# L1 attention of an audio tower: weights regrouped by block transposes and DMA, norm and transposed x made one stage earlier

## The chip, the cores and the metric

The kernel runs on one core of a Trainium2 chip. The metric is the device time of one execution in microseconds (us). Before the change three runs took 5903.63, 5907.17 and 5911.31 us; the median is 5907.17 us. All data is fp32.

## The reference

The model has five parts in a row. The change touches the end of the first and all of the second:

```python
h = tok(x)                          # 128 samples -> h[128 samples, 128 rows, 64]
h = h + l0_attn(layernorm(h))       # L1-distance attention
h = h + l0_ffn(layernorm(h))        # routed layers
h = h + l1_attn(layernorm(h))       # causal attention
h = h + l1_ffn(layernorm(h))        # mixture of experts
```

The tokenise part is two convolutions with pooling, a self-attention over 128 positions and a third convolution. The L1 attention, for each of its 8 heads, is

```python
v = (x @ wqv_w.T + wqv_b).reshape(b, t, 3 * h, d)
q, vf, vb = (v[:, :, :h], v[:, :, h:2 * h], v[:, :, 2 * h:])
k = x[:, :, None, :] * wk[None, None]
a = -sum_w |q[b,s,h,:] - k[b,t,h,:]| / sqrt(w)       # s, t: tokens
a = softmax(concat([a, zeros], axis=1), axis=1)[:, :t]
bf = jnp.einsum('bsdh,bshw->bdhw', a, vf)
bb = jnp.einsum('bdsh,bshw->bdhw', a, vb)
o = (bf + bb).sum(axis=2)
y = o * sigmoid(1.702 * o) @ fanin_w.T + fanin_b
return x + y
```

`x` is the layer norm of `h`. Because `bf` and `bb` contract different indices of `a`, the kernel needs the softmax weights in two layouts: with the query on the partitions and with the key on the partitions.

## The kernel before

The kernel is a row of blocks: `tokenise`, `l1_attention`, the routed layers, the causal attention, the experts. A block ends for all engines before the next begins. In a block every engine has its own instruction list, and semaphores order the engines. `h` stays in SBUF all the time; partition = row, then sample, then feature.

**Tokenise** goes over 16 groups of 8 samples. `run` calls `turn(n, ...)` on each engine; one turn works on three groups at once: the first convolution of group c = n+3 (`first_conv`, `first_pool`), the second of f = n+1, the attention of n, the third convolution of m = n-1. ScalarE writes the result into `h` and raises `done`. SyncE (SP) keeps and reloads the first convolution's result through DRAM (`keep`, `stack`) and loads the input two groups ahead (`load`).

**L1 attention** goes over 64 pairs of samples. `run` calls `steps(prev, this, nxt)`, 32 steps for a pair, and writes its loop body for two pairs. In a step VectorE (DVE, line 862) makes 2 or 3 and ScalarE (ACT, line 918) 1 or 2 of the four tiles |q - k| for four keys, and TensorE (PE, line 948) sums them over the width in 8 products (`quad`, 16 matmul instructions). `tiles` is a ring of four steps, so VectorE and ScalarE can be at most four steps ahead of TensorE. What else a pair needs stands at fixed steps, by the tables `VECTOR_AT`, `SCALAR_AT`, `TENSOR_AT` and `BANK_AT`. The keys come in four banks of 32. For bank b, at step `BANK_AT[stage] + 8 * b` (over 31 means the next pair's steps): the softmax (`terms`, `exp`, `total`, `inverse`, `norm`), then `turn`: TensorE transposes the four 128x128 blocks of the weights (line 960), and `keep`: ScalarE copies them from PSUM to `aS` (line 892). The other layout, `eT`, goes through DRAM: SP stores `a` to `l1_bounce` (`spill`, line 645, four DMAs of 64 KB) and loads 256 KB back (line 647). `attend`, at step 17 of the next pair, multiplies `aS` (line 1008) and `eT` (line 1012) by the values.

The norm of the next pair is also made inside these steps: VectorE's `layer_norm` (lines 803 to 825), one power on GpSimd (POOL, line 99), two transposes on TensorE (`make_x`, line 968) and VectorE's `take_x` (lines 728, 729), all for `xT` and `nxh` (x times -0.5), which the tiles and `make_q` (line 978) read.

```python
VECTOR_AT = dict(terms=5, v0=7, v1=9, sum=10, centre=11, square=12, sumsq=13, norm=16, keep=17, x=21, gate=22, q=29,
                 add=31)
TENSOR_AT = dict(v=1, terms=1, attend=17, x=17, fan=25, q=25)
BANK_AT = dict(terms=12, exp=13, total=14, inverse=15, norm=16, turn=17, keep=22)
```

## Time and profile before

| | us |
|---|---|
| median of three runs | 5907.17 |
| the profiled execution | 5921.37 |
| its span | 5919.6 |
| tokenise, until its last write of h | 0 to 321 |
| first tiles of L1 attention start | 352 |
| last product of L1 attention's quads ends | 4647 |
| L1 attention's last write of h | 4665 |
| the rest (routed, causal, experts) | 4669 to 5920 |

Over the whole span TensorE is busy 94%, VectorE 89%, ScalarE 86% and GpSimd 4%; in L1 attention alone the first three stand closer to the full time than that. Times in the rows are microseconds from the start of the span. "Busy" leaves out waits, register instructions and the issue of DMAs. A timeline row merges neighbours of one kind (x4 is four instructions), and what stands in brackets behind it is the idle time before it and what ended it. PEclk is TensorE's granted clock as a share of full speed, and DMA the busy share of 16 DMA engines.

### The profile page before, as it was taken

Reading aid. Unit: us, or ns where it says so; the run is one execution under the profiler, and the core shown is the slowest. Engines: PE = TensorE matmul, PEld = TensorE weight load, DVE = VectorE, ACT = ScalarE, POOL = GpSimd, SP = SyncE. Lnnn points to the kernel's source line nnn. Section 1 sums busy time; section 2 is a strip of 40 time slices with the busy share of each in tenths; the row PEclk is TensorE's granted clock in tenths of the full one; section 3 lists DMA queues with packets and bytes.
Section 4 is the critical chain, followed back from the end, with each engine's and each line's share of the span. In section 5 each row is a group of like instructions: output and inputs, shape, how many; then the busy total and the mean of one; then the engine's idle time right before and its main releaser. Section 6 shows DMA issues by size and latency. Waiting matters only on the chain. (4 is left out here: it accounts for less than half of the span.)

```text
span 5919.6 us, 134736 instructions
## 1 busy us (share of the span) xinstructions
PE 5556.4 (94%) x51266; PEld 2341.8 (40%) x51286; DVE 5287.8 (89%) x9225; ACT 5068.0 (86%) x7407; POOL 216.1 (4%) x210
## 2 busy tenths in 40 slices
PE   7979999999999999999999999999999778899878
PEld 3533333333333333333333333333333456666633
DVE  4679999999999999999999999999999669999877
ACT  2569999999999999999999999999999559999944
POOL 0000000000000000000000000000000120000011
PEclk9989999999999999999999999999999889999989
DMA  7601111111111111111111111111111100000000
GB/s 135 102 15 34 34 33 31 32 33 33 34 31 32 34 33 33 32 32 33 33 34 31 32 34 33 33 31 32 33 33 33 43 0 1 0 0 0 1 12 18
DMA packets 196653, 184.54 MB, mean 31 GB/s; under 512 B 43475, under 2 KB 176595, under 8 KB 186579
## 3 DMA queue, kind: packets, MB, share of 16 engines
q1 hardware_dynamic: 196178, 177.06, 12.8%
q8 instruction: 438, 7.18, 0.5%
q14 instruction: 37, 0.30, 0.0%
HBM read 101.45 MB, written 75.51 MB: 30 GB/s over the span
## 5 line engine op out<-in xcount | busy, mean ns | idle before, releaser
L918 ACT ACTIVATE l_tiles<-l_qs,l_nxh 128x1024 f32<-128x1024 f32 x3584 | 3786.2, 1143 | 264.2 <-PE banks L948 232.6
L948 PE MATMUL banks<-l_tiles,l_window 128*32 128x512 f32 x32768 | 3605.4, 594 | 74.3 <-DVE l_tiles L862 50.4
L862 DVE TENSOR_SCALAR l_tiles<-l_qs,l_xT 128x1024 f32<-128x1024 f32 x4608 | 3193.7, 749 | 140.4 <-PE banks L948 131.3
L948 PEld LDWEIGHTS banks<-l_tiles,l_window 128*32 128x32 f32 x32768 | 1018.4, 110 | 2468.7 <-issue 2240.3
L1426 ACT ACTIVATE ca_pr<-ca_sc,ca_nmax 128x128 f32<-128x128 f32 x1024 | 398.5, 401 | 4.7 <-DVE ca_nmax L1396 4.7
L99 POOL TENSOR_TENSOR l_ln_rstd<-l_ln_var,l_ln_minus_half 128x2 f32<-128x2 f32 x64 | 81.1, 1266 | 4135.6 <-DVE l_ln_var L815 4135.6
L765 DVE SCALAR_TENSOR_TENSOR banks<-banks,l_xterm,l_terms 128x128 f32<-128x128 f32 x768 | 223.4, 354 | 4.4 <-PE banks L948 4.4
L1426 ACT ACTIVATION_READ_ACCUMULATOR ca_pr<-ca_sc,ca_nmax 128x1 f32 x1024 | 205.8, 201 | 0.0
L1491 PE MATMUL banks<-caw_ident,ca_pr 128*128 128x128 f32 x1024 | 139.9, 280 | 61.7 <-DVE ca_pr L1377 61.7
L960 PEld LDWEIGHTS banks<-l1w_ident,l_a 128*128 128x128 f32 x1024 | 107.6, 141 | 216.5 <-issue 213.8
L883 ACT ACTIVATE l_a<-banks 128x512 f32<-128x512 f32 x256 | 150.4, 588 | 42.5 <-DVE banks L765 42.5
L783 DVE TENSOR_TENSOR l_a<-l_a,l_den 128x512 f32<-128x512 f32 x256 | 175.6, 686 | 0.0
L772 DVE TENSOR_REDUCE l_den<-l_a 128x4 f32<-128x516 f32 x256 | 174.9, 683 | 0.7 <-ACT l_a L883 0.7
L960 PE MATMUL banks<-l1w_ident,l_a 128*128 128x128 f32 x1024 | 168.0, 287 | 1.9 <-DVE l_a L783 1.9
L1377 DVE SCALAR_TENSOR_TENSOR ca_pr<-ca_pr,caw_later,ca_tot 128x1024 f32<-128x1024 f32 x128 | 164.5, 1285 | 4.5
L1396 DVE TENSOR_REDUCE ca_nmax<-ca_sc 128x8 f32<-128x1024 f32 x128 | 156.2, 1220 | 4.4
L1393 DVE TENSOR_TENSOR ca_sc<-banks,caw_mask 128x1024 f32<-128x1024 f32 x128 | 156.0, 1219 | 3.3 <-PE banks L1483 2.4
L1539 PE MATMUL banks<-ca_prT,ca_v 128*64 128x128 f32 x2048 | 138.6, 277 | 20.8 <-ACT ca_prT L1449 20.8
L1506 PE MATMUL banks<-ca_xT,caw_wqk 64*128 64x256 f32 x1024 | 149.8, 412 | 7.9 <-DVE ca_k L1399 4.5
L756 DVE TENSOR_TENSOR l_v<-banks,l1w_bv 128x1024 f32<-128x1024 f32 x128 | 154.5, 1207 | 0.0
L892 ACT ACTIVATE l_aS<-banks 128x512 f32<-128x512 f32 x256 | 148.1, 578 | 3.1 <-PE banks L960 3.1
L1483 PEld LDWEIGHTS banks<-ca_k,ca_q 64*128 64x128 f32 x2048 | 130.7, 189 | 42.0 <-issue 41.6
(271 smaller groups left out, 4735.0 us busy)
## 6 DMA issues: line engine op xcount, KB each, us to landing
l_bounce<-l_a SPq DMA_DIRECT2D x1024, 64.0 KB, 2.0
l_eT<-l_bounce SPq DMA_DIRECT2D x256, 256.0 KB, 3.1
tok_taps<-tok_bounce SPq DMA_DIRECT2D x96, 128.0 KB, 7.1
tok_xin<-in_x_rows_dram SPq DMA_DIRECT2D x64, 128.0 KB, 4.9
tok_bounce<-tok_h SPq DMA_DIRECT2D x16, 257.0 KB, 4.2
out_dram<-h SPq DMA_DIRECT2D x16, 256.0 KB, 2.6
tok_xin<-in_x_rows_dram SPq DMA_DIRECT2D x32, 127.9 KB, 5.6
rtw_wr<-in_rt_wr_dram SPq DMA_DIRECT2D x1, 2064.0 KB
```

The costliest lines, as they stand in the source:

```text
L756: nc.vector.tensor_tensor(v[:, b, :], PS[:, 4 + 2 * b:6 + 2 * b, :].rearrange("p a c -> p (a c)"), bv[:], ALU.add).then_inc(s.v, 1)
L765: nc.vector.scalar_tensor_tensor(out=logits, in0=logits, scalar=xterm[:, bank, c:c + 1], in1=terms[:, c // 2], op0=ALU.subtract, op1=ALU.add)\
L772: nc.vector.tensor_reduce(den[:, slot, :], a[:, slot, :, 0:T + 1], AX.X, ALU.add).then_inc(s.total, 1)
L783: nc.vector.tensor_tensor(e, e, spread(den[:, slot, :], 2, T), ALU.mult).then_inc(s.norm, 1)
L862: nc.vector.tensor_scalar(tiles[:, m, c, :], qs[:, j, :], xT[:, j, 0, key:key + 1], 0.0, ALU.subtract, ALU.max).then_inc(s.tile_vector, 1)
L918: nc.scalar.activation(tiles[:, m, c, :], qs[:, j, :], ACT.Abs, scale=0.5, bias=nxh[:, j, key:key + 1]).then_inc(s.tile_scalar, 1)
L948: mm = nc.tensor.matmul(PS[32 * c:32 * c + 32, bank % 2, :], window[:, hh, BANK_QUADS - 1 - kq:BANK_QUADS - 1 - kq + 32], tiles[:, m, :, h ...
L960: mm = nc.tensor.transpose(PS[:, 2, c * T:(c + 1) * T], a[:, slot, c, 0:T], ident[:])
L1377: nc.vector.scalar_tensor_tensor(out=pr[:, e], in0=pr[:, e], scalar=later[:, 0:1], in1=spread(tot[:, e], 2, TOK), op0=ALU.mult, op1=ALU.mult)\
L1393: nc.vector.tensor_tensor(sc[:, e], PS[:, 2:4, :].rearrange("p a (h t) -> p (a h) t", t=TOK), spread(mask[:], 1, HEADS), ALU.add).then_inc ...
L1396: nc.vector.tensor_reduce(nmax[:, e], sc[:, e], AX.X, ALU.max, negate=True).then_inc(s.nmax, 1)
L1426: last = nc.scalar.activation(pr[:, e, c, :], sc[:, e, c, :], ACT.Exp, bias=nmax[:, e, c:c + 1], accum_out=tot[:, e, c:c + 1])
```

## The change

1. In L1 attention the four TensorE transposes per bank and ScalarE's copy are gone. VectorE's new `turn` transposes each 32x32 block of the bank's weights from `a` into `aT` with one instruction, at the step (17 + 8b) at which TensorE did. SP's new `regroup` stores `aT` to DRAM (`l1_by_query`, four DMAs of 64 KB for each bank), behind the same bank's `spill`, and one DMA of 1 MB for each pair loads `aS` back, once the pair's 16 stores have landed. `aS` has another layout inside a partition: `attend` now reads runs of 8 elements, 128 elements per product as before.
2. `layer_norm`, `make_x` and `take_x` leave L1 attention. Each tokenise turn does the norm of group l = n-2 as a whole: VectorE five passes over 128x512 elements and one small one, ScalarE the square, GpSimd the power, TensorE four transposes at the turn's end, ScalarE two copies out of PSUM (x and -0.5 x). SP stores them to DRAM (`l1_x`, `l1_half`: three DMAs, 640 KB per group), five groups behind. There is one more turn at the end, and the block now waits for the last stores.
3. In L1 attention SP's `fetch` loads `xT` and `nxh` of the next pair, three DMAs of 64 KB, after `v_psum` of the pair before.

```diff
@@ tokenise, SyncE
+                def store(n, j):
+                    pairs = bass.ds(n * GP, GP)
+                    by_row = x_dram[pairs].rearrange("g p t -> p g t")
+                    sp.dma_start(by_row[0:P], xT[:, j, 0]).then_inc(stored[j], 16)
+                    sp.dma_start(by_row[P:P + D], xT[0:D, j, 0]).then_inc(stored[j], 16)
+                    sp.dma_start(half_dram[pairs].rearrange("g p t -> p g t"), xT[:, j, 1]).then_inc(stored[j], 16)
...
+                    if store_last:
+                        sp.wait_ge(s.xT, n - BEHIND + 1)
+                        store(n - BEHIND, 1 - j)
...
+                for j in range(2):
+                    sp.wait_ge(stored[j], 24 * GROUPS)
@@ tokenise, VectorE's turn
+                    if there(l):
+                        mine = h[:, bass.ds(l * GROUP, GROUP), :]
+                        dve.wait_ge(s.done, l + 1)
+                        nc.vector.tensor_reduce(ln.sum[:], mine, AX.X, ALU.add).then_inc(s.ln_sum, 1)
+                        dve.wait_ge(s.ln_sum, l + 1)
+                        nc.vector.scalar_tensor_tensor(out=ln.xc[:], in0=spread(ln.sum[:], 2, D), scalar=-1.0 / D, in1=mine,
+                                                       op0=ALU.mult, op1=ALU.add).then_inc(s.ln_centred, 1)
                     first_pool(0)
...
                     first_pool(1)
+                    if there(l):
+                        dve.wait_ge(s.ln_squared, l + 1)
+                        nc.vector.tensor_reduce(ln.var[:], ln.sq[:], AX.X, ALU.add).then_inc(s.ln_sumsq, 1)
+                        dve.wait_ge(s.ln_sumsq, l + 1)
+                        nc.vector.tensor_scalar(ln.var[:], ln.var[:], 1.0 / D, EPS, ALU.mult, ALU.add).then_inc(s.ln_var, 1)
...
+                    if there(l):
+                        dve.wait_ge(s.x_psum, l)
+                        layer_norm_end(dve, nc, l, ln, s)
+                        dve.wait_ge(s.ln_done, l + 1)
+                        nc.vector.tensor_tensor(mine, mine, ln.xn[:], ALU.add).then_inc(s.xres, 1)
                     first_pool(3)
@@ tokenise, TensorE's turn, at its end
+                    if there(l):
+                        pe.wait_ge(s.ln_done, l + 1)
...
+                        for g in range(GP):
+                            mm = nc.tensor.transpose(PS[:, 4, g * TOK:(g + 1) * TOK],
+                                                     ln.xn[:, 2 * g:2 * g + 2, :].rearrange("p b w -> p (b w)"), ident[:])
+                        mm.then_inc(s.x_psum, 1)
@@ l1_attention, SyncE
+                def fetch(n, j):
+                    sp.dma_start(xT[:, j, 0], x_dram[bass.ds(n, 1), 0:P, :].rearrange("a p t -> (a p) t")).then_inc(x_in[j], 16)
...
+                def regroup(n, j, bank):
+                    g, slot = BANKS * n + bank, bank % 2
+                    sp.wait_ge(s.turned, g + 1)
+                    rows = by_query[j].rearrange("(a r) k i x -> r a k i x", r=32)
+                    for i in range(HEADS // HP):
+                        sp.dma_start(rows[:, :, bank, i, :], aT[32 * i:32 * i + 32, slot]).then_inc(s.blocks, 16)
+                def pair(n, j, last=False):
+                    if not last:
+                        sp.wait_ge(s.v_psum, n)
+                        fetch(n + 1, 1 - j)
                     for bank in range(BANKS):
                         spill(n, j, bank)
+                        regroup(n, j, bank)
+                    sp.wait_ge(s.blocks, 16 * BANKS * QUADS * (n + 1))
+                    sp.dma_start(aS[:, j].rearrange("p k i c a b q -> p (k i c a b q)"),
+                                 by_query[j].rearrange("t k i x -> t (k i x)")).then_inc(s.aS, 16)
@@ l1_attention, VectorE
+                def turn(n, bank):
+                    g, slot = BANKS * n + bank, bank % 2
+                    dve.wait_ge(s.norm, g + 1)
+                    dve.wait_ge(s.blocks, count(16 * QUADS * (g - 1)))
+                    nc.vector.transpose(aT[:, slot].rearrange("p a (c k) -> p c a k", c=QUADS),
+                                        a[:, slot, :, 0:T].rearrange("p c (a r) -> p c a r", r=32)).then_inc(s.turned, 1)
@@ l1_attention, TensorE: turn and make_x are gone
-                    for c in range(QUADS):
-                        mm = nc.tensor.transpose(PS[:, 2, c * T:(c + 1) * T], a[:, slot, c, 0:T], ident[:])
-                    mm.then_inc(s.aT_psum, 1)
...
-                    pe.wait_ge(s.aS, BANKS * (n + 1))
+                    pe.wait_ge(s.aS, 16 * (n + 1))
...
-                                             aS[:, j, 2 * hh + b, :], start=(hh == 0), stop=False)
+                                             aS[:, j, :, hh // HP, :, hh % HP, b, :], start=(hh == 0), stop=False)
```

VectorE, L1 attention's loop body, around the first bank's `norm` (l_a with l_den) of a pair. Before:

```order
L783 TENSOR_TENSOR l_a<-l_a,l_den 128x4x128
L859 REGISTER_ALU
L862 TENSOR_SCALAR l_tiles<-l_qs,l_xT 128x1024 x2
L825 TENSOR_TENSOR h<-h,l_xn 128x128
L862 TENSOR_SCALAR l_tiles<-l_qs,l_xT 128x1024 x8
```

After:

```order
L868 TENSOR_TENSOR l_a<-l_a,l_den 128x4x128
L924 REGISTER_ALU
L927 TENSOR_SCALAR l_tiles<-l_qs,l_xT 128x1024 x2
L873 ISA
L874 STREAM_TRANSPOSE l_aT<-l_a 128x4x4x32
L927 TENSOR_SCALAR l_tiles<-l_qs,l_xT 128x1024 x8
```

The block transpose stands one step behind the norm of each of the four banks, with two tiles between them; the pieces of the layer norm are gone.

SyncE, L1 attention's loop body, one bank. Before:

```order
L645 DMA l_bounce<-l_a 16x8x128 x4
L646 REGISTER_ALU
L647 DMA l_eT<-l_bounce 32x2048
L641 REGISTER_ALU
L645 DMA l_bounce<-l_a 16x8x128 x4
```

After, the last bank of a pair and the start of the next:

```order
L714 DMA l_bounce<-l_a 16x8x128 x4
L715 REGISTER_ALU
L716 DMA l_eT<-l_bounce 32x2048
L730 DMA l_by_query<-l_aT 32x4x128 x4
L739 REGISTER_ALU
L740 DMA l_aS<-l_by_query 128x2048
L720 ISA
L720 DMA l_xT<-l_x 128x128
```

`regroup` stands behind the load of `eT`, and the load of `aS` and the `fetch` behind the pair's last `regroup`.

VectorE, the tokenise turn, from the softmax's normalisation (`tok_prob`) to the turn's end. Before:

```order
L320 RECIPROCAL tok_total<-tok_total 128x8
L322 TENSOR_TENSOR tok_prob<-tok_prob,tok_total 128x1024
L291 TENSOR_REDUCE tok_h1raw<-banks 128x64 x2
L300 TENSOR_REDUCE tok_h2raw<-banks 128x128 x2
L291 TENSOR_REDUCE tok_h1raw<-banks 128x64 x2
```

After:

```order
L360 TENSOR_TENSOR tok_prob<-tok_prob,tok_total 128x1024 [waits tok_recip]
L94 TENSOR_TENSOR tok_ln_xn<-tok_ln_xc,tok_ln_rstd 128x512 [waits tok_ln_root,tok_x_psum]
L366 TENSOR_TENSOR h<-h,tok_ln_xn 128x512 [waits tok_ln_done]
L313 REGISTER_ALU
L317 TENSOR_REDUCE tok_h1raw<-banks 128x64 [waits tok_conv1_0]
L317 TENSOR_REDUCE tok_h1raw<-banks 128x64 [waits tok_conv1_1]
...
L332 TENSOR_REDUCE tok_ln_sum<-h 128x8 [waits tok_done]
L334 SCALAR_TENSOR_TENSOR tok_ln_xc<-tok_ln_sum,h 128x512 [waits tok_ln_sum]
L317 TENSOR_REDUCE tok_h1raw<-banks 128x64 [waits tok_h1,tok_conv1_0]
```

Two passes now stand ahead of the turn's last `first_pool` and two ahead of the next turn's first.

## Rows read from the trace of the kernel before

**Rows 1.** Stretches, us: busy of each engine (instructions), PEclk, DMA share, GB/s.

```profile
160.00:200.00 40.00, 38.94 (x288) 20.46 (x288) 28.85 (x44) 19.90 (x58) 0.00 (x0) 1.00 0.86 127
1500.00:3000.00 1500.00, 1473.47 (x14268) 525.39 (x14260) 1419.87 (x2591) 1400.72 (x1451) 29.32 (x23) 1.00 0.13 33
```

**Rows 2.** Timeline of GpSimd in L1 attention: start, length, engine, line, what.

```profile
1514.75 1.27 POOL L99 TENSOR_TENSOR l_ln_rstd<-l_ln_var,l_ln_minus_half 128x2 f32<-128x2 f32 x1 [66.91 <-DVE l_ln_var L815]
...
1649.08 1.27 POOL L99 TENSOR_TENSOR l_ln_rstd<-l_ln_var,l_ln_minus_half 128x2 f32<-128x2 f32 x1 [66.70 <-DVE l_ln_var L815]
```

**Rows 3.** Groups by line, 1500 to 3000 us: busy us, mean ns, idle before.

```profile
L948 PE MATMUL banks<-l_tiles,l_window 128*32 128x512 f32 x11448 | 1259.1, 594 | 26.5 <-DVE l_tiles L862 18.0 <-ACT l_tiles L918 8.4
...
L783 DVE TENSOR_TENSOR l_a<-l_a,l_den 128x512 f32<-128x512 f32 x90 | 61.8, 686 | 0.0
...
L960 PE MATMUL banks<-l1w_ident,l_a 128*128 128x128 f32 x356 | 58.4, 287 | 0.0
...
L892 ACT ACTIVATE l_aS<-banks 128x512 f32<-128x512 f32 x90 | 52.0, 578 | 0.0
...
L728 DVE COPY l_xT<-banks 128x256 f32<-128x256 f32 x22 | 9.3, 422 | 0.0
...
L803 DVE TENSOR_REDUCE l_ln_sum<-h 128x2 f32 x23 | 6.5, 282 | 0.0
```

**Rows 4.** Timeline of L1 attention: one TensorE and one VectorE neighbourhood.

```profile
402.99 0.66 PE L960 MATMUL banks<-l1w_ident,l_a 128*128 128x128 f32 x4
403.57 1.10 PE L978 MATMUL banks<-l_xT,l1w_wq 64*64 64x128 f32 x32
...
500.65 0.28 DVE L803 TENSOR_REDUCE l_ln_sum<-h 128x2 f32<-128x128 f32 x1
...
500.84 1.41 DVE L862 TENSOR_SCALAR l_tiles<-l_qs,l_xT 128x1024 f32<-128x1024 f32 x2
```

**Rows 5.** Timeline: last bank's norm, its DMAs, and the pair's attend.

```profile
1569.47 0.69 DVE L783 TENSOR_TENSOR l_a<-l_a,l_den 128x512 f32<-128x512 f32 x1
1570.18 3.22 SPq L645 DMA_DIRECT2D l_bounce<-l_a  x4
1574.88 0.31 SPq L647 DMA_DIRECT2D l_eT<-l_bounce  x1
...
1591.68 1.97 PE L1008 MATMUL banks<-l_aS,l_v 128*64 128x128 f32 x32
```

**Rows 6.** DMA issues: count, KB each, us from issue to landing.

```profile
l_bounce<-l_a SPq DMA_DIRECT2D x1024, 64.0 KB, 2.0
...
exw_select_f<-in_ex_select_dram SPq DMA_DIRECT2D x1, 1024.0 KB, 6.6
```

**Rows 7.** Timeline of tokenise: one steady turn.

```profile
160.53 1.23 DVE L322 TENSOR_TENSOR tok_prob<-tok_prob,tok_total 128x1024 f32<-128x1024 f32 x1
...
175.04 1.23 DVE L322 TENSOR_TENSOR tok_prob<-tok_prob,tok_total 128x1024 f32<-128x1024 f32 x1
...
176.18 1.28 DVE L291 TENSOR_REDUCE tok_h1raw<-banks 128x64 f32<-128x512 f32 x2
...
177.67 1.13 PE L403 MATMUL banks<-tok_xin,tok_w 48*128 48x512 f32 x4
```

**Rows 8.** Timeline of the routed layers: GpSimd's power for 8 samples.

```profile
4678.54 1.64 POOL L99 TENSOR_TENSOR rt_ln_rstd<-rt_ln_var,rt_ln_minus_half 128x8 f32<-128x8 f32 x1 [9.43 <-DVE rt_ln_var L89]
```

**Rows 9.** Timeline: L1 attention before its first pair.

```profile
344.93 0.28 DVE L803 TENSOR_REDUCE l_ln_sum<-h 128x2 f32<-128x128 f32 x1
...
349.11 1.98 PE L978 MATMUL banks<-l_xT,l1w_wq 64*64 64x128 f32 x32 [0.71 <-DVE l_nxh L729]
```

**Rows 10.** Timeline: L1 attention's last pair.

```profile
4651.47 2.45 SPq L645 DMA_DIRECT2D l_bounce<-l_a  x4
...
4655.40 0.31 SPq L647 DMA_DIRECT2D l_eT<-l_bounce  x1
4658.56 3.32 PE L1008 MATMUL banks<-l_aS,l_v 128*64 128x128 f32 x32 [6.41 <-DMA l_eT<-l_bounce]
```

More of the change, by code:

```diff
@@ L115, with tokenise @@
 WIDE = L1_LEN + 2
-def tokenise(nc, A, h, PS, early):
+def tokenise(nc, A, h, PS, early, x_dram, half_dram):
     with ExitStack() as ctx:
@@ L161, in tokenise @@
         h3 = p.sb("h3", [P, GP, L2_LEN + 2])
-        s = p.sems("weights half_set veps root scale rows folded shift0 shift merged edges_a edges_b warm "
-                   "h1 h2 qk_psum q k e_half e v_psum v nmax exp recip norm pT probT out h3 c3 done bounced taps")
+        ln = layer_norm_buffers(p, GROUP)
+        xT = p.sb("xT", [P, 2, 2, GP, TOK])
+        s = p.sems(LN_SEMS + "weights veps root scale rows folded shift0 shift merged edges_a edges_b warm "
+                   "h1 h2 qk_psum q k e_half e v_psum v nmax exp recip norm pT probT out h3 c3 done bounced taps x_psum xT xres")
         bounce = nc.dram_tensor("tok_bounce", [2, P, WIDE], F32, kind="Internal").ap()
+        stored = [p.sem(f"stored{j}") for j in range(2)]
         x_in = [p.sem(f"x_in{j}") for j in range(2)]
@@ L508 @@
 THREE_AT = (1, 3)
-VECTOR_AT = dict(terms=5, v0=7, v1=9, sum=10, centre=11, square=12, sumsq=13, norm=16, keep=17, x=21, gate=22, q=29,
-                 add=31)
+VECTOR_AT = dict(terms=5, v0=7, v1=9, gate=22, q=29, add=31)
 SCALAR_AT = dict(gate=21)
-TENSOR_AT = dict(v=1, terms=1, attend=17, x=17, fan=25, q=25)
-BANK_AT = dict(terms=12, exp=13, total=14, inverse=15, norm=16, turn=17, keep=22)
+TENSOR_AT = dict(v=1, terms=1, attend=17, fan=25, q=25)
+BANK_AT = dict(terms=12, exp=13, total=14, inverse=15, norm=16, turn=17)
 def vector_keys(at):
@@ L841, in step @@
                         normalise(due[0], bank)
-                    if nxt and at == VECTOR_AT['x']:
-                        take_x(*nxt)
+                    due, bank = bank_due('turn', at, prev, this)
+                    if due:
+                        turn(due[0], bank)
                     if nxt and at == VECTOR_AT['q']:
@@ L903, in step @@
                         exponentials(due[0], bank)
-                    due, bank = bank_due('keep', at, prev, this)
-                    if due:
-                        keep(due[0], due[1], bank)
                     if prev and at == SCALAR_AT['gate']:
@@ L1021, in step @@
                 def step(at, prev, this, nxt):
-                    due, bank = bank_due('turn', at, prev, this)
-                    if nxt and at == TENSOR_AT['q']:
-                        pe.wait_ge(s.x, nxt[0] + 1)
-                    if due:
-                        turn(due[0], bank)
                     if prev and at == TENSOR_AT['v']:
```

164 lines of the change are left out of this document (70 added, 94 removed).

## The prediction

> **What bounds the kernel now.** I read the busy times by stretch first, then the groups by line, the timeline of a steady stretch, and last the edges of the two stages the change touches. L1 attention is 4300 us of 5920, and 64 equal pairs. Over 1500 to 3000 us TensorE is busy 1473.5 of 1500 us, VectorE 1419.9, ScalarE 1400.7, at full granted clock, 2.4 GHz [rows 1]. The loop body has two pairs and comes round in 1649.08 - 1514.75 = 134.33 us [rows 2], so a pair takes 67.17 us, and 1500 us hold 22.33 pairs. Per pair: TensorE 66.0 us busy, VectorE 63.6, ScalarE 62.7. TensorE is the bound, with only 1.2 us of a pair idle, put down to waits for tiles [rows 3]; VectorE is 2.4 us of work behind it. So what TensorE sheds is gained only until VectorE takes over. In tokenise TensorE is also the bound, 38.9 of 40 us, with VectorE at 28.9 and the DMA engines 86% busy [rows 1].
>
> **L1 attention, the steady pair.** TensorE loses four times four transposes. They are 0.66 us long, but the next instruction starts 0.58 us after their first [rows 4]: 4 x 0.58 = 2.3 us. `make_x` is two more transposes, half of such a four: 0.3 us. TensorE: 66.0 - 2.6 = 63.4. ScalarE loses four copies of 0.578 us [rows 3]: 62.7 - 2.3 = 60.4, so it is out of the question as a bound.
>
> VectorE loses ten instructions of the norm and `take_x`, from the 0.17 us kind to the copy of 0.42 us; L803 with 0.282 us is typical, and L728 is the longest [rows 3]. Most stand among others, where a 0.28 us instruction delays the next by only 0.19 [rows 4]. Together 2.0 us (2.8 by their lengths). It gains four block transposes over 128x512 elements. No row of before has one. The nearest is the normalisation of the same tile, 128x512 from SBUF to SBUF, 0.686 us [rows 3], or 0.60 from start to start by the same 0.09 of overlap. From below the bound is half of that; from above twice the length, 1.37 us, if fp32 goes through at half the rate. I take 0.60, since every 128x512 pass that moves each element once has about that length: 2.4 us. VectorE: 63.6 - 2.0 + 2.4 = 64.0 us.
>
> So VectorE becomes the bound, with TensorE 0.6 us behind. Two engines that near each other cost each other more waits, but the ring of four steps lets VectorE run on while TensorE does its lumps (values, attend, q). Before, 1.2 us were lost over the busiest engine; I take 0.9 now, between 0 and 2: a pair of 64.9 us. That is 67.17 - 64.9 = 2.27 us less, times 64 = **-145 us**. Ends: 64.0 gives -203; 66.0 gives -75.
>
> **The new road of the weights.** `attend` needs `aS` at step 17, and the last bank's norm is at step 8. Before, from that norm at 1569.47 to the attend at 1591.68 are 22.2 us, and the load of `eT` is issued at 1574.88 [rows 5]. Behind it stand four issues of 64 KB (2.45 us [rows 10]), their landing (2.0) and the 1 MB load, for which the nearest row is another 1 MB load, 6.6 us [rows 6]: 1575.2 + 2.45 + 2.0 + 6.6 = 1586.3, 5.4 us before it is needed. If VectorE no longer runs as far ahead of TensorE, 2 to 3 us of that go. It is hidden, by the nine steps between norm and attend; were that cover gone, each us would cost 64. What is queued on SP behind the aS wait is the `fetch` of the next pair (needed only at step 25) and the next bank's spill (due at step 16): neither late. VectorE's wait for `blocks` is for stores two banks old. `attend` reading in runs of 8: I count nothing, since TensorE's operand has the same number of columns.
>
> **Tokenise, the steady turn.** A turn is 175.04 - 160.53 = 14.51 us [rows 7]. TensorE gets four transposes, 0.58 us: the least. VectorE gets five passes of 0.6 to 0.7 us and a small one, 3.2 to 3.6 us, and has about 4 us idle (28.9 busy of 40 [rows 1]). But two of the passes stand behind the normalisation and before `first_pool(3)`, which ends at 177.46, while TensorE's next `first_conv` waits for it and starts at 177.67 [rows 7]: 0.2 us of slack against 1.3. Two more stand before the next `first_pool(0)`. I take 1.6 us a turn, over 11 turns with all work: **+18**. In the four turns after, without first convolution, the chain is softmax, transposes, copy; 1.3 us of passes and 0.6 of transposes come before the next turn's transposes: 1.8 x 4 = **+7**. Range of both: +9 to +55. ScalarE's square and two copies, 1.9 us a turn, lie in its idle half [rows 1].
>
> The stores add 640 KB a turn. By L1 attention's share (0.13 of 67.2 us for 2 MB, [rows 1]) that is 2.8 us of all 16 engines, on 0.86 x 14.5 = 12.5: 15.3 us of 16.1. It fits, barely.
>
> **The edges.** The additional turn is a chain with nothing beside it: five passes 3.5, a small one 0.2, the square 0.7, GpSimd's power for 8 samples 1.6 [rows 8], transposes 1.0, two copies 1.2, eight hand-overs 0.8, and the last stores 4.0 (their issue 1.4, landing 2.6): **+13**. L1 attention's prologue loses what lies between 344.93 and 349.11 [rows 9]: **-4**; the first fetch lies under the folding of the weights. At the last pair the attend starts at 4658.56, 3.2 us after the issue of the last `eT` [rows 10]. Now 0.3 + 2.45 + 2.0 + 6.6 us pass from that issue: 4666.8, **+8**.
>
> **Sum.** -145 + 18 + 7 + 13 - 4 + 8 = -103 us. The profiled execution took 5921.4 us, 14 more than the median; it would take 5818. On the median of 5907.2 that is **5804 us**.
>
> **A rule against it.** [rows 3] show TensorE's four transposes at 0.66 us for 512 columns, against my 0.69 for VectorE. The Trainium skill (VectorE: DVE Perf Modes, The three transpose paths and Rules for kernel authors) gives VectorE's transpose of 128x128 in bf16 as 311 ns and sends full 128x128 transposes to TensorE where PSUM will do as the destination. Four times 311 ns would be 1.24 us a bank, an estimate from that page, and VectorE would stand at 66.6 us instead of 64.0. No row of before shows which holds.
>
> **Rivals.** (A) The block transpose of fp32 runs at half rate, 1.37 us, 1.28 from start to start. VectorE: 63.6 - 2.0 + 5.1 = 66.7, with 0.5 of waits 67.2: nothing gained in the pairs, and the +42 of stages and edges remain: 5949 us, slower. It decides from about 1.1 us a transpose. For it: two bytes or four may matter in a transpose, and no row excludes it. Against: a pass of the same size over the same tile in fp32 costs 0.686 us [rows 3], with arithmetic in it. (B) The weights come late. If the 1 MB load with its 128 destinations takes 12 us, beside instruction loads and on a tighter lead, TensorE waits 2 to 3 us in each pair: about 5960 us. Against it speaks the slack of 5.4 us. (C) Tokenise becomes bound by its DMAs: the share of 0.86 leaves 2 us a turn, and the additional 640 KB go in pieces of 512 bytes. At 19 us a turn instead of 16.1, +3 x 13 = +39: 5843 us. (D) It does not do what it says: TensorE's transposes were no cost, because VectorE and ScalarE set the pace anyway through the ring, and the pair stays at 66.5: -43 + 42: no change. Against it: TensorE's idle time is only 1.2 us.
>
> **How the numbers follow.** The forecast, between 5746 (pair at 64.0) and 5880 (pair at 66.0 with a worse tokenise), has a chance of 0.66; C 0.10; A 0.12; B 0.06; D 0.06. The range of 8 in 10 takes the forecast, C, and a little of D: 5746 to 5892. A measurement of this kernel tells 0.2% (12 us) from no change. Faster by more: 0.66 + 0.10 + 0.04 = 0.80; within: 0.06; slower: 0.14.
>
> **What would show it.** In the profile after: VectorE's transpose of 128x512 at 0.69 us (A: above 1.1); VectorE busy over 64 us a pair and the busiest, TensorE at 63.4, a period of about 129.8 us for two pairs; attend with no wait for the load of `aS` (B: a wait there in every pair); a turn of tokenise at 16.1 us, and TensorE's `first_conv` waiting for `first_pool` (C: waits for taps or input in its place); L1 attention starting some 30 us later. I am wrong if the pair is over 66.2 us, or if tokenise grows by over 60.

## The result and the profile after

| | before | changed |
|---|---|---|
| median, us | 5908.5 (5903.6 to 5911.3, 4 runs) | 5835.3 (5834.1 to 5836.5, 4 runs) |
| profiled execution, us (its span) | 5921.4 (5919.6) | 5834.1 (5832.1) |

The ratio is 0.9877, with a 95% interval of 0.9860 to 0.9894: 73 us faster, where 103 were forecast. The two profiled spans lie 87.5 us apart, since that of before is 13 us over its median of four runs (14 over the three of the table ahead of the prediction) and that of after is not.

The same two stretches of the changed kernel (tokenise, then L1 attention), against [rows 1]; columns as there:

```profile
160.00:200.00 40.00, 36.21 (x272) 19.67 (x268) 35.32 (x57) 22.55 (x62) 3.27 (x2) 1.00 0.96 162
1500.00:3000.00 1500.00, 1466.91 (x14254) 497.57 (x14258) 1453.93 (x2522) 1395.06 (x1398) 0.00 (x0) 1.00 0.25 69
```

To turn these into a pair I need its length in the same stretch. `gate_tanh` runs once a pair, and its row (ScalarE: count, shortest/median/longest ns, first to last start) gives (3026.2 - 1519.8) / 23 = 65.50 us. The second row, ScalarE's tiles from the first to the last, spans all 64 pairs: 4553.1 - 374.0 = 4179.1 us, 65.30 a pair.

```profile
L950 ACT ACTIVATE l_sig<-banks x24: 254/262/268, 1519.8 to 3026.2; 128x128 f32<-128x128 f32 x24
...
L967 ACT ACTIVATE l_tiles<-l_qs,l_nxh x3584: 1127/1135/1157, 374.0 to 4553.1; 128x1024 f32<-128x1024 f32 x200
```

The same two rows of the kernel before, its line numbers:

```profile
L898 ACT ACTIVATE l_sig<-banks x23: 263/274/287, 1529.2 to 3009.1; 128x128 f32<-128x128 f32 x23
...
L918 ACT ACTIVATE l_tiles<-l_qs,l_nxh x3584: 1128/1142/1182, 352.5 to 4643.4; 128x1024 f32<-128x1024 f32 x200
```

They give 67.27 us in that stretch and 4290.9 us for the stage. So a pair went from 67.27 to 65.50 us, the stage lost 111.8 us. Per pair TensorE is busy 64.0 us now (1466.9 x 65.50 / 1500), VectorE 63.5, ScalarE 60.9. The three are closer than before and more is lost over the busiest: 1.5 us instead of 1.2.

Groups by line of the changed kernel, 1500 to 3000 us (L997 the products of the tiles, L1040 the half of `attend` that reads `aS`, L874 the block transpose), against [rows 3]:

```profile
L997 PE MATMUL banks<-l_tiles,l_window 128*32 128x512 f32 x11724 | 1296.0, 594 | 33.4 <-DVE l_tiles L927 18.8 <-ACT l_tiles L967 13.3
...
L874 DVE STREAM_TRANSPOSE l_aT<-l_a 128x512 f32<-128x512 f32 x91 | 64.0, 704 | 0.0
...
L1040 PE MATMUL banks<-l_aS,l_v 128*64 128x128 f32 x736 | 45.3, 276 | 0.0
```

The transpose costs 0.704 us for a bank, and `attend`'s products never waited (0.0): the road of the weights over DRAM is hidden in every steady pair. In one pair the 1 MB load is issued at 1633.79 us, lands after 4.8 us (the median of all 64), and `attend` starts at 1646.24, so 7.6 us are left. What the waits say (engine, waiting line, releaser: us in total, times, longest), 1500 to 3000 us:

```profile
PEld banks L997 <- ACT l_tiles L967: 117.7, 203, 1.4
ACT l_a L944 <- DVE banks L850: 55.6, 46, 2.0
ACT l_tiles L967 <- PE banks L997: 49.3, 80, 1.3
```

Of the kernel before, the same first two waits:

```profile
PEld banks L948 <- ACT l_tiles L918: 71.0, 157, 1.1
...
ACT l_a L883 <- DVE banks L765: 14.6, 23, 0.6
```

ScalarE's exponential (L944) now waits 2.4 us a pair for VectorE to add the terms to the logits (L850), before 0.7, and TensorE's weight loads wait more for ScalarE's tiles (117.7 us instead of 71.0; its products wait 13.3 us for them, before 8.4, and 18.8 for VectorE's, before 18.0). Two places of the timeline of the changed kernel show such waits:

```profile
1504.25 0.60 ACT L944 ACTIVATE l_a<-banks 128x512 f32<-128x512 f32 x1 [1.80 <-DVE banks L850]
...
1644.39 1.92 PE L997 MATMUL banks<-l_tiles,l_window 128*32 128x512 f32 x16 [0.23 <-ACT l_tiles L967]
```

A turn of tokenise, timeline of the changed kernel (L360 the softmax's last product, L94 and L366 the norm's end and the addition to `h`, L317 `first_pool`, L457 `first_conv`), against [rows 7]:

```profile
158.73 1.23 DVE L360 TENSOR_TENSOR tok_prob<-tok_prob,tok_total 128x1024 f32<-128x1024 f32 x1
159.87 0.68 DVE L94 TENSOR_TENSOR tok_ln_xn<-tok_ln_xc,tok_ln_rstd 128x512 f32<-128x512 f32 x1
160.59 0.69 DVE L366 TENSOR_TENSOR h<-h,tok_ln_xn 128x512 f32 x1
161.20 1.28 DVE L317 TENSOR_REDUCE tok_h1raw<-banks 128x64 f32<-128x512 f32 x2
...
162.63 1.13 PE L457 MATMUL banks<-tok_xin,tok_w 48*128 48x512 f32 x4 [0.49 <-DVE tok_h1raw L317]
...
174.41 0.20 DVE L358 RECIPROCAL tok_total<-tok_total 128x8 f32<-128x8 f32 x1 [0.57 <-ACT tok_prob L415]
174.65 1.23 DVE L360 TENSOR_TENSOR tok_prob<-tok_prob,tok_total 128x1024 f32<-128x1024 f32 x1
```

15.92 us instead of 14.51. `first_conv` waits for `first_pool`, which stands behind the two new passes. The last turns have no first convolution. From 305 to 335 us TensorE's granted clock is 0.50 (1.2 GHz), after 15 us in which it was busy for 10.6; the kernel before has such stretches too, from 280 to 295 and from 310 us on. The same 16 products of the third convolution in a steady turn and there:

```profile
172.18 2.10 PE L538 MATMUL banks<-tok_h,tok_w 64*128 64x256 f32 x16
...
315.77 3.79 PE L538 MATMUL banks<-tok_h,tok_w 64*128 64x256 f32 x16
```

The end of the stage, with the additional turn (L422 the last write of `h`, L430 the last copy, L241 the last store, L720 L1's first load):

```profile
332.79 0.84 ACT L422 ACTIVATE h<-banks,tok_shift 128x256 f32<-128x256 f32 x2 [6.19 <-PE banks L538]
...
341.63 0.59 ACT L430 ACTIVATE tok_xT<-banks 128x512 f32<-128x512 f32 x1
...
343.32 0.62 SPq L241 DMA_DIRECT2D l_half<-tok_xT  x1
349.86 0.37 SPq L720 DMA_DIRECT2D l_xT<-l_x  x1
```

And the last pair of L1 attention, against [rows 10]:

```profile
4565.61 0.32 SPq L716 DMA_DIRECT2D l_eT<-l_bounce  x1
4565.98 1.86 SPq L730 DMA_DIRECT2D l_by_query<-l_aT  x4
4569.57 0.34 SPq L740 DMA_DIRECT2D l_aS<-l_by_query  x1
4574.47 3.20 PEld L1040 LDWEIGHTS banks<-l_aS,l_v 128*64 128x64 f32 x32 [15.96 <-DMA l_aS<-l_by_query]
```

Here alone `attend` waits for `aS`, 8.9 us after the issue of the last `eT`; before it was 3.2 us. The load of 1 MB took 4.9 us to land.

### The profile page after: what moved, and what is told of

It is laid out like the page before. It is cut to its first block and busy times, and to the rows that moved or that the text cites. A ratio compares the mean times of both kernels' runs of the same rounds, so it can differ in the third digit from the quotient of the medians.

```text
span 5832.1 us, 133464 instructions
## 1 busy us (share of the span) xinstructions
PE 5428.1 (93%) x50178; PEld 2225.8 (38%) x50198; DVE 5331.3 (91%) x8937; ACT 4971.3 (85%) x7199; POOL 161.0 (3%) x162
## 5 line engine op out<-in xcount | busy, mean ns | idle before, releaser
L997 PE MATMUL banks<-l_tiles,l_window 128*32 128x512 f32 x32768 | 3622.6, 594 | 92.6 <-DVE l_tiles L927 49.5
L997 PEld LDWEIGHTS banks<-l_tiles,l_window 128*32 128x32 f32 x32768 | 1016.5, 110 | 2553.7 <-issue 2197.4
L944 ACT ACTIVATE l_a<-banks 128x512 f32<-128x512 f32 x256 | 150.3, 587 | 149.3 <-DVE banks L850 149.3
L850 DVE SCALAR_TENSOR_TENSOR banks<-banks,l_xterm,l_terms 128x128 f32<-128x128 f32 x768 | 222.5, 350 | 3.2 <-PE banks L997 3.2
L1518 PE MATMUL banks<-caw_ident,ca_pr 128*128 128x128 f32 x1024 | 139.9, 280 | 61.2 <-DVE ca_pr L1404 61.2
L874 DVE STREAM_TRANSPOSE l_aT<-l_a 128x512 f32<-128x512 f32 x256 | 180.1, 703 | 0.1
L1510 PE MATMUL banks<-ca_k,ca_q 64*128 64x128 f32 x2048 | 143.9, 280 | 0.8 <-issue 0.8
L1518 PEld LDWEIGHTS banks<-caw_ident,ca_pr 128*128 128x128 f32 x1024 | 109.6, 141 | 84.3 <-DVE ca_pr L1404 80.6
L1040 PE MATMUL banks<-l_aS,l_v 128*64 128x128 f32 x2048 | 127.4, 278 | 15.1 <-DMA l_aS<-l_by_query 15.1
```

The source lines that it names most:

```text
L850: nc.vector.scalar_tensor_tensor(out=logits, in0=logits, scalar=xterm[:, bank, c:c + 1], in1=terms[:, c // 2], op0=ALU.subtract, op1=ALU.add)\
L874: nc.vector.transpose(aT[:, slot].rearrange("p a (c k) -> p c a k", c=QUADS), a[:, slot, :, 0:T].rearrange("p c (a r) -> p c a r", r=32)). ...
L997: mm = nc.tensor.matmul(PS[32 * c:32 * c + 32, bank % 2, :], window[:, hh, BANK_QUADS - 1 - kq:BANK_QUADS - 1 - kq + 32], tiles[:, m, :, h ...
L1510: mm = nc.tensor.matmul(PS[:, 2 + a, hp * TOK:(hp + 1) * TOK], q[rows, kslot, hp, kb % 2, kb // 2, :], k[rows, kslot, hp, kb % 2, kb // 2, ...
L1518: mm = nc.tensor.transpose(PS[:, 4 + c // 4, (c % 4) * TOK:(c % 4 + 1) * TOK], pr[:, b % 2, c, :], ident[:])
```

## The experiments

The question was why a pair did not come down to 64.9 us. Theory A: the pair goes by the busiest engine plus what the ring of four lets through, and VectorE, not TensorE, took the rest of the gain. Theory B: VectorE's work hides, and what TensorE kept (changing from one group of matmuls to the next) is the rest. One table first. The ratio is to runs of the kernel before taken together with each kernel, whose median went from 5908.5 to 5915.4 us, so kernels are compared by ratios. Each row is read as above (pair by the `gate_tanh` rows, busy times per pair by the 1500 us stretch, stage by ScalarE's first and last tile, "exp waits" the total of the wait of the exponential for the addition of the terms in the 1500 us, a dash where it is not among those listed):

| kernel | median, us | ratio to before [95%] | pair | TensorE | VectorE | ScalarE | stage | exp waits |
|---|---|---|---|---|---|---|---|---|
| before | 5908.5 | 1 | 67.27 | 66.1 | 63.7 | 62.8 | 4290.9 | 14.6 |
| changed | 5835.3 | 0.9877 [0.9860, 0.9894] | 65.50 | 64.0 | 63.5 | 60.9 | 4179.1 | 55.6 |
| e1 weights only | 5855.1 | 0.9908 [0.9892, 0.9925] | 66.18 | 64.6 | 65.5 | 61.0 | 4225.7 | 53.6 |
| e2 norm only | 5881.5 | 0.9953 [0.9936, 0.9969] | 66.28 | 65.6 | 61.5 | 62.7 | 4230.9 | - |
| e3b two transposes | 5893.9 | 0.9974 [0.9964, 0.9985] | 66.41 | 64.1 | 65.8 | 60.9 | 4239.5 | 71.7 |
| e4 one block | 5763.6 | 0.9751 [0.9734, 0.9767] | 64.29 | 63.4 | 61.6 | 60.8 | 4106.7 | 14.1 |
| e5 three at 3, 5 | 5805.9 | 0.9817 [0.9801, 0.9834] | 65.05 | 63.9 | 63.5 | 61.1 | 4151.7 | 33.8 |
| e10 three at 2, 5 | 5808.5 | 0.9823 [0.9806, 0.9839] | 65.03 | 63.9 | 63.5 | 61.1 | 4150.7 | 27.2 |
| e6 three at 3 | 5809.1 | 0.9826 [0.9809, 0.9842] | 64.98 | 63.8 | 61.1 | 64.5 | 4155.3 | - |
| e11 three at 5 | 5799.4 | 0.9813 [0.9797, 0.9830] | 64.81 | 63.7 | 61.2 | 64.5 | 4144.9 | - |
| e7 transpose later | 5843.5 | 0.9880 [0.9864, 0.9897] | 65.60 | 64.3 | 63.6 | 60.9 | 4187.0 | 57.9 |
| e9 halved by GpSimd | 5832.7 | 0.9858 [0.9842, 0.9875] | 65.49 | 64.0 | 63.6 | 60.9 | 4179.8 | 53.8 |
| e12 norm ahead | 5818.3 | 0.9839 [0.9823, 0.9856] | 65.47 | 64.0 | 63.5 | 60.9 | 4179.0 | 51.0 |
| e13 three edits | 5785.0 | 0.9789 [0.9775, 0.9802] | 64.79 | 63.7 | 61.4 | 64.6 | 4144.2 | - |

### The two halves

**Weights alone.** The kernel before with the block transposes and the road over DRAM (TensorE's `turn` and ScalarE's `keep` go); the norm stays in L1.

```diff
@@ BANK_AT
-    ..., norm=16, turn=17, keep=22)
+    ..., norm=16, turn=17)
@@ VectorE's step, behind normalise
+                    due, bank = bank_due('turn', at, prev, this)
+                    if due:
+                        turn(due[0], bank)
```

> The kernel before with one half of the change alone: the block transposes on VectorE and the weights' road over DRAM; the norm and the transposes of x stay in L1, the tokenise stage is the one of before. VectorE's busy time per pair becomes 63.6 + 4 x 0.70 = 66.4 us, TensorE's about 64.4. Theory A (a pair is set by the busiest engine plus what the ring of four lets through): VectorE is now the bound, a pair takes 66.6 to 67.6 us where it took 67.17, so -35 to +30 us for the stage, and with the last pair's longer tail (+6) the whole stands at 5875 to 5945 us. Rival B (what counts is TensorE's own path, and VectorE's work hides beside it): a pair falls by the 1.6 us that it fell by with the whole change, to 65.6, and the time is about 5908 - 100 + 6 = 5814 us.

**Norm alone.** The changed kernel with `turn` on TensorE and `keep` on ScalarE as before, `regroup` and the load of `aS` out.

> The changed kernel with the other half alone: norm and transposed x come out of the tokenise stage and are loaded from DRAM, but the weights are turned on TensorE and copied by ScalarE as in the kernel before. Theory A: VectorE's busy time per pair is 63.6 - 2.9 = 60.7 us, TensorE's 64.1 + 4 x 0.5 = 66, so TensorE sets the pair at 66.2 to 67.0 us: -10 to -60 us in the stage against +35 us for the longer tokenise stage and its edges, in all 5880 to 5930 us. Neither half is then worth anything alone. Rival B (VectorE plays no part): no gain in the pair at all beyond the two transposes of make_x (0.3 us a pair, -20 us): 5920 to 5935 us.

Stretch of 1500 to 3000 us of weights alone:

```profile
1500.00:3000.00 1500.00, 1464.30 (x14168) 494.78 (x14168) 1484.19 (x2720) 1383.22 (x1385) 28.09 (x22) 1.00 0.24 65
```

Of norm alone:

```profile
1500.00:3000.00 1500.00, 1485.06 (x14444) 533.81 (x14444) 1391.86 (x2397) 1418.10 (x1472) 0.00 (x0) 1.00 0.13 36
```

Weights alone took 0.92% off, norm alone 0.47%. In the stage they took 65.2 us (4290.9 - 4225.7) and 60.0 us off, the whole change 111.8: nearly their sum of 125. Weights alone came out below both the 5875 to 5945 us of Theory A and its pair of 66.6 to 67.6, and B's 65.6 us for the pair fell too. Norm alone lies in Theory A's ranges (5881.5 us, a pair of 66.28), but its interval excludes 1, so that neither half is worth anything by itself is wrong for both. In each half one engine stands at the top, VectorE with 65.5 us in the first and TensorE with 65.6 in the second, and the pair is that plus 0.7 us. I had VectorE at 66.4 in the first because I added the lengths of the instructions. Four transposes displace 4 x 0.62, not 4 x 0.70 (from one to the next instruction of VectorE it is 0.08 less than its length), and its 72 tiles a pair take 743 instead of 749 ns each, for a reason that no run shows. Together that is some 0.75 of the 0.9 us.

### More and less of VectorE

**Two transposes a bank**, the second into a buffer nobody reads (ScalarE's next exponential into the same `a` waits for the second one):

```diff
@@ turn
+                    dve.wait_ge(s.again, g)
+                    nc.vector.transpose(aX[:].rearrange("p a (c k) -> p c a k", c=QUADS),
+                                        a[:, slot, :, 0:T].rearrange("p c (a r) -> p c a r", r=32)).then_inc(s.again, 1)
```

> The changed kernel with the block transpose made twice a bank (the second one into a scratch buffer that nobody reads): +0.70 us of VectorE four times a pair, 66.35 us busy. Theory A (VectorE is already behind TensorE in the steps where these lie): the pair rises by at least 1.5 us of the 2.8, to 67.1 to 68.3 us, the time by 95 to 175 us to 5930 to 6010 us. Rival B (the pair has 2.0 us of VectorE idle time, which takes the first 2.0 us of it): +0.8 us a pair, +50 us, about 5885 us.

**One block of sixteen.** This leaves out 15 of the 16 blocks; the buffer is zeroed once, and `attend` multiplies zeros there, with the same instructions:

```diff
@@ turn
-                    nc.vector.transpose(aT[:, slot].rearrange("p a (c k) -> p c a k", c=QUADS),
-                                        a[:, slot, :, 0:T].rearrange("p c (a r) -> p c a r", r=32)).then_inc(s.turned, 1)
+                    nc.vector.transpose(aT[:, slot, 0, 0:32], a[:, slot, 0, 0:32]).then_inc(s.turned, 1)
```

> The changed kernel with one 32 x 32 block of the 16 of a bank transposed, the rest of the buffer left at zero: this part of the computation is left out, and the products with these weights are then of wrong values, with the same instructions elsewhere. It takes about 0.6 us off VectorE four times a pair (61.1 us busy). Theory A (part of TensorE's gain was lost to waits for VectorE's tiles in steps 1 to 12): the pair falls by 0.3 to 0.8 us, to 64.8 to 65.3 us, the time by 20 to 50 us to about 5785 to 5815 us. Rival B (what is missing of the forecast is the cost of switching between groups of matmuls, which stays on TensorE): the pair stays within 0.15 us of 65.55, the time within 10 us of 5835.

With one block, the stretch, the transpose's group and the waits:

```profile
1500.00:3000.00 1500.00, 1480.34 (x14552) 513.87 (x14556) 1438.24 (x2568) 1419.47 (x1425) 0.00 (x0) 1.00 0.25 70
```

```profile
L875 DVE STREAM_TRANSPOSE l_aT<-l_a 128x32 f32<-128x32 f32 x93 | 18.9, 203 | 0.0
```

```profile
PEld banks L997 <- ACT l_tiles L967: 71.5, 185, 0.8
...
ACT l_a L944 <- DVE banks L851: 14.1, 23, 0.6
```

With two transposes:

```profile
1500.00:3000.00 1500.00, 1447.29 (x14052) 491.21 (x14048) 1487.04 (x2576) 1374.51 (x1377) 0.00 (x0) 1.00 0.25 68
```

Taking 0.5 us off each transpose (1.9 us a pair of VectorE's busy time) took 1.21 us off the pair and 72 us off the kernel (5763.6 against 5835.3; in the stage alone 4179.1 - 4106.7 = 72.4); B, with a change of 10 us at most, is refuted. TensorE was relieved of no work and is busy 63.4 us a pair in it, the very number of the prediction; the 0.6 us more in the changed kernel stand in the same products, which follow each other at 110.5 ns instead of 109.4 (1296.0 us for 11724 and 1304.3 us for 11924), and a pair has 512 of them. The exponential's wait fell from 55.6 to 14.1 us, the level of before, and the wait of TensorE's weight loads for ScalarE's tiles from 117.7 to 71.5. The gain is larger than I expected (0.3 to 0.8 us a pair).

Adding a second transpose costs 0.91 us a pair, for 2.3 us more of VectorE: close to Rival B's 0.8, below Theory A's 1.5. VectorE's work is neither hidden nor paid in full. With the first transposes 0.65 us are paid for each us (1.21 of 1.85), with the second 0.39 (0.91 of 2.34).

### The place of the work

**Three tiles at steps 3 and 5** instead of 1 and 3 of each bank, and **at 2 and 5**:

```diff
-THREE_AT = (1, 3)
+THREE_AT = (3, 5)
```

For 2 and 5 the table is `(2, 5)`, and the line that sums `own_key` over these steps follows it.

> The changed kernel with VectorE's two steps of three tiles moved from steps 1 and 3 of each bank to 3 and 5, away from the step in which the block transpose now lies. No work is added or taken away. Theory A1 (what is lost against TensorE's own 63.4 us is VectorE falling behind in the steps next to its bank work): the pair falls from 65.55 to 64.9 to 65.4 us, the time by 10 to 40 us to 5795 to 5825 us. Rival (the loss goes by VectorE's total of 63.5 us and not by its places): the same within 10 us of 5835. A rise would say that the later steps, with the addition of the terms (three operations, 0.87 us) at step 4, are the tighter ones.

> The changed kernel with VectorE's two steps of three tiles at 2 and 5 of each bank: apart from both the transpose (step 1) and the addition of the terms (step 4), so that VectorE's steps 0 to 7 have 1.9, 2.0, 2.0, 1.3, 2.1, 2.0, 1.9 and 1.4 us of work by the rows of the changed kernel, and ScalarE, which makes one tile in step 5, has its exponential (0.6 us) there. If evenness decides, the pair is at or below the 65.05 us of steps 3 and 5: 64.7 to 65.05 us, 5785 to 5806 us. If only ScalarE's relief in step 5 made the gain there, it is the same as steps 3 and 5: 5800 to 5810 us.

With 3 and 5, stretch and waits:

```profile
1500.00:3000.00 1500.00, 1473.82 (x14354) 501.87 (x14348) 1464.19 (x2537) 1408.90 (x1408) 0.00 (x0) 1.00 0.26 69
```

```profile
ACT l_a L944 <- DVE banks L850: 33.8, 34, 1.4
```

No engine's work changed (VectorE 63.5 and TensorE 63.9 us a pair), and the pair fell by 0.45 us, the kernel by 0.6% (ratio 0.9817 against 0.9877). What Theory A1 says of places holds. The evenness that I argued for 2 and 5 is worth nothing more; both have step 5 in common, in which ScalarE has its exponential and makes one tile instead of two.

**The transpose one step later** (`turn=18`), in a step of two tiles:

> The changed kernel with the block transpose one step later in VectorE's order, in a step with two tiles instead of three. Theory A1 (local lateness decides): the pair falls by 0.1 to 0.4 us, 5808 to 5829 us; the weights come 1.8 us later, which their slack bears. Rival (only the total decides): within 8 us of 5835.

0.9880, as the changed kernel: moving the transpose by this one step changes nothing. What is left is the link that the waits name, VectorE late at the addition of the terms (step 4), the exponential behind it at step 5 in ScalarE's order, and ScalarE's tiles behind that. The wait of the exponential orders the kernels that share all their work (57.9, 55.6, 33.8, 27.2 us for pairs of 65.60, 65.50, 65.05, 65.03). That the order is also the cause is not shown; an exponential one step later would test it and was not tried. The last link speaks against so simple a chain: the wait of TensorE's weight loads for ScalarE's tiles is 125.6 us with steps 3 and 5 and 134.6 with 2 and 5, more than the 117.7 of the changed kernel, and yet these pairs are shorter.

**One step of three tiles**, at 3 (`(3,)`) and at 5: four tiles a pair go from VectorE to ScalarE.

```diff
-THREE_AT = (1, 3)
+THREE_AT = (5,)
```

> The changed kernel with one step of three tiles a bank instead of two: four tiles a pair go from VectorE (-4 x 0.66 = -2.6, to 60.9 us busy) to ScalarE (+4 x 1.05 = +4.2, to 65.2 us). By the theory that a pair takes the busiest engine plus 0.6 to 0.8 us where one engine stands alone at the top, ScalarE sets 65.8 to 66.0 us a pair: 5845 to 5865 us. Rival (ScalarE, with few steps of its own beside its tiles, keeps up at its busy time, and VectorE's relief shows as in the run with one block): 65.2 us or less, 5815 us or less.

> The changed kernel with one step of three tiles a bank, in step 5, where ScalarE has the exponential and the tanh. With the one step at 3 the pair took 64.98 us with ScalarE at 64.5 us busy. If the place matters for ScalarE as it did for VectorE, the pair falls to 64.6 to 64.9 us (5785 to 5804 us); if ScalarE's total alone sets it, it stays at 65.0 us within 0.1 (5803 to 5815 us).

At 3, the stretch:

```profile
1500.00:3000.00 1500.00, 1472.13 (x14362) 502.43 (x14358) 1410.46 (x2449) 1489.55 (x1502) 0.00 (x0) 1.00 0.26 70
```

ScalarE goes to the top with 64.5 us, and yet the pair is 64.98, only 0.4 us over it; I expected 65.8 to 66.0. At step 5 it is 64.81, 0.3 over it. The rival of the expectation (65.2 us or less, 5815 us or less) holds. In both, the exponential's wait for VectorE is gone from the list of waits; that this is why ScalarE does well at the top is not shown. The two kernels' intervals overlap; the stage (4155.3 against 4144.9 us) leans to step 5. Nor do the ratios tell step 5 alone from steps 3 and 5 (0.9813 and 0.9817); only the pair does, 64.81 against 65.05 us.

### Tokenise

**The third store out**, and with it ScalarE's copy of minus half of x; L1 makes it on GpSimd from the loaded x:

```diff
@@ store
-                    sp.dma_start(half_dram[pairs].rearrange("g p t -> p g t"), xT[:, j, 1]).then_inc(stored[j], 16)
@@ L1 attention, GpSimd
+                def halve(n, j):
+                    pool.wait_ge(x_in[j], x_loads(n, j))
+                    nc.gpsimd.tensor_tensor(nxh[:, j], xT[:, j, 0], less[:], ALU.mult).then_inc(s.halved, 1)
```

> The changed kernel without the third store of the tokenise stage (minus half of the transposed x): ScalarE makes one copy a turn fewer (0.59 us) and 256 KB a turn fewer are written, and L1 makes the values from the loaded x on GpSimd, which is idle there. Theory: a tokenise turn is set by the exchange between TensorE's convolutions and VectorE's pools, not by the DMA engines at 0.96 busy: it stays at 15.9 us within 0.15, the last stores land 1 to 2 us sooner, the L1 pair stays at 65.55; in all 5825 to 5835 us. Rival C of the prediction in a weaker form (the transfers do press on the turn): the turn falls to 15.4 us or less, 5815 to 5828 us. If GpSimd's product disturbs VectorE or comes late for ScalarE's first tile, the pair rises instead.

**The norm's end ahead of the reciprocal** in VectorE's order:

```diff
@@ tokenise, VectorE's turn
                     second_pool(0)
+                    if there(l):
+                        dve.wait_ge(s.x_psum, l)
+                        layer_norm_end(dve, nc, l, ln, s)
+                        dve.wait_ge(s.ln_done, l + 1)
+                        nc.vector.tensor_tensor(mine, mine, ln.xn[:], ALU.add).then_inc(s.xres, 1)
                     if there(n):
                         dve.wait_ge(s.exp, n + 1)
...
-                    if there(l):
...
                     first_pool(3)
```

> The changed kernel with the norm's last multiplication and the addition to h (0.65 us each) put ahead of the reciprocal of the softmax sums in VectorE's order of the tokenise stage, where VectorE waits 0.57 us a turn for ScalarE's exponentials. Theory (the turn is set by VectorE's row of work, which the convolutions wait for): the turn falls from 15.92 to 15.2 to 15.5 us, the time by 6 to 12 us over some 15 turns, to 5823 to 5829 us. Rival (the turn is set by the road of the attention, sums to probabilities to their transposes, which now starts 0.7 us later): the turn stays or rises by up to 0.7 us, 5835 to 5845 us.

The reciprocal runs once a turn; its rows (count, ns, first to last start) in the changed kernel, without the third store, and with the norm's end ahead:

```profile
L358 DVE RECIPROCAL tok_total<-tok_total x15: 202/203/204, 96.1 to 320.1; 128x8 f32<-128x8 f32 x15
```

```profile
L357 DVE RECIPROCAL tok_total<-tok_total x15: 203/203/204, 99.9 to 323.8; 128x8 f32<-128x8 f32 x15
```

```profile
L363 DVE RECIPROCAL tok_total<-tok_total x15: 193/194/203, 99.8 to 311.4; 128x8 f32<-128x8 f32 x15
```

Over 14 turns that is 16.00 us a turn in the changed kernel, 15.99 without the store and 15.11 with the norm's end ahead. These means mix the steady turns with the last ones. The nine steady turns alone, by the starts of the product behind the reciprocal, take 15.92 us (110.95 to 254.27), 15.93 (114.76 to 258.15) and 15.25 (115.31 to 252.56).

Without 256 of the 640 KB a turn it stayed, but that run alone says little of the DMA engines, since their busy share hardly fell (0.94 after 0.96, from 160 to 200 us). The other run says more: with all stores in place the turn fell to 15.25 us, while the share rose to 1.03. So the DMA engines at 0.96 did not set the turn of 15.92. The ratio without the store, 0.9858, is not told apart from 0.9877.

The norm's end ahead took 0.67 us off the steady turn, inside the 15.2 to 15.5 us expected; VectorE's wait for the exponentials shrank from 12.6 us in 15 turns to 2.7. Its theory holds, and the rival of a turn that stays or rises is out. The kernel gained 0.38% (0.9839 against 0.9877, each uncertain by 0.17%), which is 22 us with an uncertainty of some 14, where 6 to 12 were expected. Of the 12 us by which 14 turns are shorter in the profiles, about 9 go by 0.67 a turn. The rest lies in the last turns, in which TensorE's granted clock was 1.00 from 300 to 315 us here and 0.63 in the changed kernel; whether the edit brings that every time is open.

### The best version

Three edits together: three tiles at step 5 alone, GpSimd's product for the third store, the norm's end ahead of the reciprocal.

> The changed kernel with three edits together: one step of three tiles a bank, at 5 (pair 64.81 us instead of 65.5, ratio to the kernel before 0.9813 where the change alone has 0.9877); the norm's end ahead of the reciprocal in the tokenise stage (turn 15.1 us, ratio 0.9839); and the third store replaced by GpSimd's product in L1 (no gain by itself, but the row with 15.1 us turns shows the DMA engines at 1.03 busy, so the 256 KB a turn may press now). If the edits add up, the ratio is 0.9877 - 0.0064 - 0.0038 = 0.9775, about 5777 us; if the DMA engines had become the limit of the turn, the store saved gives another 3 to 8 us, 5769 to 5774 us. Rival (the shorter turns only move the wait to the last stores, and L1 starts no sooner): 5795 to 5800 us.

```profile
1500.00:3000.00 1500.00, 1475.52 (x14424) 503.62 (x14420) 1421.29 (x2455) 1494.50 (x1506) 19.47 (x23) 1.00 0.25 68
```

5785.0 us, ratio 0.9789 [0.9775, 0.9802]: 127 us faster than the kernel before, about 50 faster than the change alone. The edits add up to 0.9775, about 5777 us, which is the end of the interval; the rival's 5795 to 5800 us lie further off, and L1's first tile does start sooner (349.8 us, 374.0 in the changed kernel). No further gain from the store shows: the steady turn is 15.25 us (107.73 to 244.99 over nine) with and without it.

## Why the prediction was right, and where it was off

The change is faster, by less than forecast: 5835 measured, 5804 forecast, within its range. On the profiled executions it was 5818 against 5834, a miss of 16 us. The other half of the miss is the 14 us that I took off because the profiled execution of before stood that far over its median: the changed kernel's own profiled execution lies within 1 us of its median.

| term | forecast | measured (profiled executions) |
|---|---|---|
| 64 pairs | -145 | -111.8 (4290.9 to 4179.1) |
| tokenise, the turns | +18 +7 | +13 (end of the last write of `h`, 320.7 to 333.6) |
| additional turn and stores | +13 | +13 (349.9 - 333.6 = 16.2; before 3.0) |
| prologue | -4 | -5 (first tile 374.0 - 349.9 = 24.1; before 28.8) |
| last pair's tail | +8 | +6 (8.9 us from `eT`'s issue to `attend`; before 3.2) |
| what follows L1 | 0 | -3 |

The pairs alone missed by 33 us. That only 16 show is luck in part: the terms around them came out about 18 us better than forecast, 12 of it in the turns of tokenise. There the steady turns gave nearly what was forecast, +14.2 in ten turns, and the last turns +4.7; but the second turn's `tok_prob` started at 96.35 us instead of 102.40, for which the added work gives no reason, and that took 6 off.

- **TensorE to 63.4 us: right**, but seen only with VectorE relieved (63.4 with one block). In the changed kernel it is 64.0.
- **The transpose at the price of the normalise: right**, 0.704 us and 0.62 from start to start, against 0.69 and 0.60. Rival A is out. The reason given was too wide: not every 128x512 pass has that length, since the trace of before has one of 0.43 us (L677, a multiplication by a scalar) and a reciprocal of 3.34 us (L690). The Trainium skill (VectorE: DVE Perf Modes, The three transpose paths) has 311 ns for 128x128 in bf16, from which I had estimated 1.24 us a bank. The measured 0.704 us decides against that estimate, but not against the 311 ns of the Trainium skill. A line through 0.704 us for 128x512 and 0.203 us for 128x32 in fp32 gives 0.30 us for one of 128x128, an estimate from these two runs. What fails is taking it four times, where one instruction does the whole bank.
- **VectorE at 64.0 and the bound: wrong by 0.5 us.** It is at 63.5, and TensorE with 64.0 stays the busiest. VectorE's 72 tiles a pair took 744 instead of 749 ns, 0.36 us of the 0.5.
- **"I take 0.9 now": the step that failed.** With three engines at 64.0, 63.5 and 60.9 us, 1.5 us are lost over the busiest, and 2.1 over TensorE's own 63.4. I took the loss to fall from 1.2 to 0.9 when the ring lets VectorE run ahead; it rose. With 0.5 us taken off each transpose, the loss over TensorE's 63.4 is 0.8, so 1.2 of the 2.1 us come from VectorE's work. How near the second engine stands doesn't give the loss by itself: it is 0.6 to 0.7 in e1, e2 and e3b, where one engine leads by 0.9 us or more, but 1.2 in the kernel before, where TensorE leads by 2.4, 1.1 in e5 with the same busy times as the changed kernel, and 0.3 to 0.5 in e6 and e11, where ScalarE leads by 0.8. The places of the work count too. I had in mind only that TensorE waits for VectorE's tiles; besides, the exponential on ScalarE waits 2.4 us a pair for VectorE. I had struck ScalarE off as "out of the question as a bound"; it is none, but it waits for one neighbour and is waited for by the other. The pair came to 65.5 instead of 64.9 us, and the stage lost 112 instead of 145 us: 33 us.
- **Weights' road hidden: right.** Rival B is out; the 1 MB load landed in 4.9 us, sooner than the 6.6 us I took from another of that size.
- **Tokenise: the mechanism right, the turn 15.92 us against 16.1**, with `first_conv` waiting for `first_pool`. The DMA engines are 0.96 busy and not the bound, as the 15.25 us at 1.03 show: rival C is out in this kernel. The +13 of the turns carries an uncertainty: in the profiles of eight kernels with the same tokenise stage (e2, e3b, e4, e5, e6, e7, e10, e11) the second turn's `tok_prob` starts between 92.5 and 100.6 us and L1's first tile between 368.5 and 378.4.
- **Rival D** (the pair stays at 66.5) is out too: 65.5.
